# Graph network with two layers: who issues the first layer's loads of query blocks and destination rows

## Chip, cores, metric

The kernel runs on one core of a Trainium2 chip. The metric is the device time in microseconds, from the first instruction to the last.

## What is computed

There are 12,500 nodes of 128 features and 400,000 edges: `src` and `dst` are node numbers, sorted by `dst`. The first layer is an attention over edges, the second a weighted sum over edges:

```
q, k, v   = x @ Wq + bq, x @ Wk + bk, x @ Wv + bv
enc       = cos((node_vec[src] - edge_weight) * time_w + time_b)      # 32 columns
e         = concat(enc, edge_attr_64) @ We
alpha     = sum(q[dst] * (k[src] + e)) / 8          per head, 2 heads of 64
a         = softmax of alpha over the edges of one dst
x1        = layernorm(x + segment_sum((v[src] + e) * a, dst) + x @ Wskip + bskip)
out       = layernorm(x1 + segment_sum(edge_weight * x1[dst], src) @ W1.T + b1)
```

## The kernel before

**Tiles.** An edge tile has 128 edges, one to a partition (TILES = 3125), and a group has four tiles (G = 4). Nodes stand in NB = 98 blocks of 128. Since edges are sorted by destination, the first layer walks groups and blocks together: STEPS = 880 steps, each for one group and one block; a table made on the chip says which. Eight steps are a round (ROUND = 8, 110 rounds); a softmax over edges of one destination is carried on from round to round.

**One step of the first layer.** SP loads: the step's row of the edge table (`took`, for a step one round ahead), the edge attributes in two transfers (`feat`), the destination numbers of the group spread over 128 partitions (`node_row_of`), the block of queries (`qb`, 128 x 128), and for the round's max the destination numbers of the group in two partitions (`drow`). Each has a semaphore and a ring of slots, and SP waits for the slot's last reader before it issues. POOL gathers the 128 rows of `kv_scratch` for each of the four tiles by one indirect DMA each (`gather_stage`), and for every second step computes the time argument with two operations of its own (`arg_stage`). DVE, ACT and PE do the rest: sine, transposes, projection of the edge features, one-hot matrices, products and sums.

**One round.** `pen_stage` (DVE) and `gap_stage` (ACT) read `drow`, which has 16 partitions (step of the round times head) of 513 numbers; then two scans along edges, small transposes, and an exponential give the weights of the round.

**Order.** Every engine has its own instruction list, written by `at(i, k, (stage, ahead), ...)`: in iteration k of a loop that is unrolled over 16 steps, each engine runs its stages for the step `k + ahead`. Engines keep in step by semaphores alone. POOL's list for a step is the four gathers, and after those of an even step the `arg_stage` of the two steps before. ACT's list is `featc_stage` (15 ahead), `weigh_stage` (2 ahead), and at some steps the sine, the gap, the small copy and the exponentials.

**Before the first layer** the tables and projections are made. SP then dumps the walk table, waits for the dumps, and waits at last for `s_tab`, which DVE gives after a histogram that the second layer needs; only then does it begin the first loads. **The second layer** gathers nothing: POOL scatters rows with four indirect DMAs a step.

The loads in question, as SP issues them:

```python
wait(sp, s_qg, st.before(QS))
sp.dma_start(qb[:, r, :], q_d[bass.ds(blk * P, P), :]).then_inc(s_q[r], 16)
...
sp.dma_start(drow[n:n + 2, bass.ds(half, 1), :].rearrange("p k e -> p (k e)"), from_prev).then_inc(s_drow, 16)
```

Of the kernel before, what the change touches and what calls it, by code (L numbers as in the profile page):

```python
# [23 lines left out]
P = 128  # L24
G = 4
# [24 lines left out]
def build(nc, x, src, dst, attr, weight, node_vec, time_w, time_b, Wq, bq, Wk, bk, Wv, bv, We, Wskip, bskip, W1, b1, out):  # L50
# [36 lines left out]
    with ctx:  # L87
# [19 lines left out]
        tables_d = nc.dram_tensor("tables_scratch", (P, CHUNK * NCHUNKS, 4), F32).ap()  # L107
        walk_d = nc.dram_tensor("walk_scratch", (STEPS, 4), I32).ap()
        nodes_d = nc.dram_tensor("nodes_scratch", (1 + GROUPS * G * P,), F32).ap()

# [78 lines left out]
        pen = oh_all[0:ROWS, QS * G * P:QS * G * P + G * P + 1]  # L189
        gap, pm, ms = (oh_all[0:ROWS, (QS + j) * G * P + 1:(QS + j + 1) * G * P + 1] for j in (1, 2, 3))  # L190
        rel0 = sb("rel0", [P, 2, ROUND, G])
        alpha = sb("alpha", [P, 2, G, ROUND, HEADS])
# [130 lines left out]
        s_ex, s_wv, s_agg, s_acc = sem("s_ex"), sem("s_wv"), sem("s_agg"), sem("s_acc")  # L323
        s_wdump, s_steps = sem("s_wdump"), sem("s_steps")
        s_far = sem("s_far")
# [213 lines left out]
        def _(sp):  # L539
# [93 lines left out]

            def step_load(st, half, other, landed, formed, freed, rows, walked):
                k, r, n = st.k, st.k % QS, 2 * st.k
# [3 lines left out]
                row, rest, blk = within(row, E - P), within(rest, E - G * P), within(blk, NB - 1)  # L639
# [4 lines left out]
                from_prev = nodes_d[bass.ds(grp * G * P, G * P + 1)].rearrange("(a n) -> a n", a=1).to_broadcast([2, G * P + 1])  # L644
                wait(sp, s_feat, st.before(KS))
                sp.dma_start(feat[:, k, 0, TD:TD + MSG], attr[bass.ds(row, P), :]).then_inc(s_msg[k], 16)
                sp.dma_start(feat[:, k, 1:G, TD:TD + MSG],
                             attr[P:E, :][bass.ds(rest, (G - 1) * P), :].rearrange("(g p) c -> p g c", p=P)).then_inc(s_msg[k], 16)
                wait(sp, s_oht, st.before(QS))
                sp.dma_start(node_row_of[:, r, :], nodes_d[1:1 + GROUPS * G * P][bass.ds(grp * (G * P), G * P)].rearrange("(a n) -> a n", a=1)  # L650
                             .to_broadcast([P, G * P])).then_inc(s_bc[r], 16)
                wait(sp, s_qg, st.before(QS))
                sp.dma_start(qb[:, r, :], q_d[bass.ds(blk * P, P), :]).then_inc(s_q[r], 16)
                if k == 0:
                    wait(sp, s_pen, freed)
                    wait(sp, s_gap, freed)
                    wait(sp, s_drow, rows)
                if k % BATCH == BATCH - 1:
                    wait(sp, s_arg, SpStep(st.i, k + 1 + ROUND).batch() - VS // BATCH + 1)
                if k == ROUND - 1 and follows:  # L660
                    sp.wait_ge(s_steps, walked)
                sp.dma_start(drow[n:n + 2, bass.ds(half, 1), :].rearrange("p k e -> p (k e)"), from_prev).then_inc(s_drow, 16)

            def step_loads(i):
                half, other = parity(i), parity(i + 1)
                landed, formed, freed, rows, walked = (v if isinstance(i, int) else sp.compute_val(v) for v in (16 * (i + 1), i, i - 1, 16 * ROUND * i, 16 * (i + 2)))
                for k in range(ROUND):
                    step_load(SpStep(i, k), half, other, landed, formed, freed, rows, walked)

# [102 lines left out]
        def _(pool):  # L772
# [3 lines left out]
            for k in range(2):  # L776
                pool.wait_ge(s_nout[k], 48 * (FG // 2))

            def gather_stage(st):
# [289 lines left out]
        def _(act):  # L1069
# [43 lines left out]
            def sine_stage(st):  # L1113
# [3 lines left out]
                act.activation(enc, enc, ACT.Sin, bias=zero[:, :], scale=-2.0 * PI_BELOW).then_inc(s_enc, 1)  # L1117

            def gap_stage(st):

                n, par = st.round(), st.k // ROUND
                act.wait_ge(s_drow, 16 * ROUND * (n + 1))
# [114 lines left out]
        def _(dve):  # L1237
# [259 lines left out]
            def pen_stage(st):  # L1497

                n, par = st.round(), st.k // ROUND
                dve.wait_ge(s_drow, 16 * ROUND * (n + 1))  # L1500
# [367 lines left out]
```

## Time and profile before

| | us |
|---|---|
| median of 3 runs | 10751.44 (10747.43 to 10756.19) |
| the profiled execution, its own time | 10755.42 |
| its span | 10753.6 |
| first gather to last gather of the first layer | 337.5 to 5401.1 |

| engine | busy us | share of the span |
|---|---|---|
| PE | 8122.8 | 76% |
| DVE | 8496.5 | 79% |
| ACT | 4452.0 | 41% |
| POOL | 7663.0 | 71% |

The shares are means over stages with different limits, and POOL's leaves out the pauses between its DMA instructions. SP has no row, since issuing a DMA isn't counted as busy; its DMAs are seen as rows of "SPq". Busy time of a DMA_INDIRECT of POOL is the time in which POOL makes its descriptors, not the transfer.

### The profile page before, as it was taken

What the parts mean: (1) busy time and instruction counts of PE and PEld (TensorE: products, weight loads), DVE (VectorE), ACT (ScalarE), POOL (GpSimd) and SP (SyncE); (2) the same over time, 40 slices, a digit from 0 to 9 for tenths busy, and PEclk for the clock granted to TensorE, in tenths of its full rate; (3) what the DMA queues carried; (4) which work ended last, traced back from release to release, by engine and by line L of the source; (5) the groups of instructions that cost most, each with busy time, mean ns of one, the idle gap of its engine ahead of it and who ended that gap; (6) DMA issues with size and microseconds to landing.
All of it is one profiled execution on the core that took longest, in us unless ns stands there. A gap on an engine that the chain in (4) does not pass through costs nothing.

```text
span 10753.6 us, 265221 instructions
## 1 busy us (share of the span) xinstructions
PE 8122.8 (76%) x52864; PEld 7559.5 (70%) x52865; DVE 8496.5 (79%) x20487; ACT 4452.0 (41%) x18126; POOL 7663.0 (71%) x7644
## 2 busy tenths in 40 slices
PE   5577777777777777777747777888888888888755
PEld 2577677777777777777747777777777787787744
DVE  6788888888888888888885555788888878878756
ACT  1255555555555555555533333333333333333300
POOL 0577777777777777777737777777777777777700
PEclk8788888888888888888865555788888878878787
DMA  5566666666666666666622222455555545554443
GB/s 175 130 174 174 174 174 173 172 173 174 173 175 172 172 173 174 174 173 173 173 60 68 67 68 71 130 133 133 133 133 133 133 132 133 134 131 132 125 110 92
DMA packets 1646739, 1526.64 MB, mean 142 GB/s; under 512 B 796583, under 2 KB 1367619, under 8 KB 1646499
## 3 DMA queue, kind: packets, MB, share of 16 engines
q1 hardware_dynamic: 1374244, 848.34, 31.9%
q0 software_dynamic: 272384, 677.07, 22.3%
q8 instruction: 39, 0.64, 0.0%
q14 instruction: 72, 0.59, 0.0%
HBM read 1269.62 MB, written 254.87 MB: 142 GB/s over the span
## 4 chain that ended last, share of the span: by engine, by line
POOL 18%; issue 14%; DVE 5%; DMA 4%; PE 4%; DVEq 3%; ACT 1%; ACTq 1%; POOLq 0%; SPq 0%
POOL message_scratch L834 18%; DMA message_scratch<-ohT,idx 4%; PE bank L1035 2%; DVE y_all L1701 2%; DVEq L510 1%; DVE arena L1764 1%; DMA kve<-message_scratch 1%; PE bank L1024 1%; PE bank L1006 1%; DVEq L357 0%; ACT ohT L1203 0%; ACTq L510 0%; DVEq L1764 0%; DVE oh L1719 0%; ACT ohT L1204 0%
## 5 line engine op out<-in xcount | busy, mean ns | idle before, releaser
L785 POOL DMA_INDIRECT kv<-kv_scratch,arena x3520 | 3629.2, 1031 | 1357.1 <-issue 1256.6
L834 POOL DMA_INDIRECT message_scratch<-ohT,idx x3232 | 3623.6, 1121 | 1078.8 <-issue 920.6
L1035 PE MATMUL bank<-oh,kve 128*128 128x128 f32 x8640 | 1631.5, 347 | 762.9 <-DVE arena L1764 726.7
L1203 ACT ACTIVATE ohT<-bank,kv 128x128 f32<-128x128 f32 x3232 | 921.2, 368 | 2829.1 <-DMA message_scratch<-ohT,idx 2712.9
L1035 PEld LDWEIGHTS bank<-oh,kve 128*128 128x128 f32 x8640 | 1416.0, 242 | 954.2 <-DVE arena L1764 888.5
L1104 ACT ACTIVATE arena<-arena,weights 128x65 f32<-128x65 f32 x7040 | 1771.5, 337 | 2.7 <-PE bank L943 2.3
L1006 PE MATMUL bank<-ones,featT 98*128 98x1 f32 x6464 | 1117.4, 294 | 375.6 <-ACT kv L1187 284.3
L1006 PEld LDWEIGHTS bank<-ones,featT 98*128 98x128 f32 x6464 | 1095.5, 256 | 428.0 <-issue 382.4
L943 PE MATMUL bank<-arena,oh 128*128 128x130 f32 x7040 | 1224.6, 330 | 214.9 <-DVE acc L1605 209.2
L943 PEld LDWEIGHTS bank<-arena,oh 128*128 128x128 f32 x7040 | 1117.0, 240 | 273.0 <-issue 204.5
L1755 DVE TENSOR_TENSOR oh<-irow,kv 128x768 f32<-128x768 f32 x720 | 690.0, 958 | 715.7 <-PE bank L1035 676.3
L1024 PE MATMUL bank<-acc,oh 128*128 x6464 | 1247.3, 353 | 0.0
L1111 ACT ACTIVATE featT<-bank 96x512 f32<-96x512 f32 x880 | 520.6, 592 | 1705.6 <-PE bank L916 1699.7
L934 PE MATMUL bank<-arena,ohT 128*128 128x128 f32 x7040 | 1133.5, 315 | 0.0
L1024 PEld LDWEIGHTS bank<-acc,oh 128*128 128x128 f32 x6464 | 1091.6, 255 | 0.1
L934 PEld LDWEIGHTS bank<-arena,ohT 128*128 128x128 f32 x7040 | 1080.0, 234 | 0.4 <-issue 0.2
L924 PE MATMUL bank<-We,featT 96*128 96x128 f32 x7040 | 996.7, 288 | 0.7 <-ACT featT L1111 0.7
L924 PEld LDWEIGHTS bank<-We,featT 96*128 96x128 f32 x7040 | 931.8, 206 | 1.9 <-ACT featT L1111 1.1
L916 PE MATMUL bank<-ident,feat 128*96 128x128 f32 x3520 | 653.0, 317 | 333.9 <-ACT feat L1117 304.3
L1701 DVE TENSOR_TENSOR_SCAN y_all<-ones,y_all,kv 98x512 f32<-98x512 f32 x707 | 901.2, 1275 | 0.2
L916 PEld LDWEIGHTS bank<-ident,feat 128*96 128x96 f32 x3520 | 440.0, 143 | 392.6 <-ACT feat L1117 265.0
L1441 DVE TENSOR_TENSOR feat<-feat,brow 128x256 f32<-128x256 f32 x440 | 187.3, 426 | 637.4 <-POOL feat L799 637.4
(220 smaller groups left out, 12006.2 us busy)
## 6 DMA issues: line engine op xcount, KB each, us to landing
kve<-message_scratch SPq DMA_DIRECT2D x2160, 129.0 KB
kve<-nodes_scratch SPq DMA_DIRECT2D x880, 256.0 KB
feat<-in_edge_attr_dram SPq DMA_DIRECT2D x880, 96.0 KB
feat<-block_scratch SPq DMA_DIRECT2D x812, 98.0 KB
kv<-kv_scratch,arena POOLq DMA_INDIRECT x3520
arena<-q_scratch SPq DMA_DIRECT2D x880, 64.0 KB
message_scratch<-ohT,idx POOLq DMA_INDIRECT x3232
feat<-in_edge_attr_dram SPq DMA_DIRECT2D x880, 32.0 KB
```

Source lines behind the costliest of these rows:

```text
L785: pool.indirect_dma_start(kv[:, k, g, :], None, kv_d, bass.IndirectOffsetOnAxis(ap=took[:, j, g, 0:1].bitcast(I32), axis=0)).then_inc(s_ga ...
L834: pool.indirect_dma_start(msg_d, bass.IndirectOffsetOnAxis(ap=idx[:, k, g:g + 1], axis=0), sum_ring[:, k % RING1, g, :], None).then_inc(s_ ...
L916: op = pe.transpose(featT_ps[:, g * P:(g + 1) * P], feat[:, k, g, :], ident[:, :])
L924: op = pe.matmul(e_ps[st.k % 2][:, g * P:(g + 1) * P], featT[:, st.k % 2, g * P:(g + 1) * P], We1[:, :], start=True, stop=True)
L934: op = pe.matmul(q_ps[st.k % 2][:, g * P:(g + 1) * P], ohT[:, r, g * P:(g + 1) * P], qb[:, r, :], start=True, stop=True)
L943: op = pe.matmul(agg_ps[st.k % 2], oh[:, st.k % QS, g, :], wv[:, st.k % 2, g, :, :].rearrange("p h c -> p (h c)"), start=(g == 0), stop=(g ...
L1006: op = pe.matmul(banks[0][:, g:g + 1], found1[0:NB, st.k % 2, g * P:(g + 1) * P], ones[0:NB, 0:1], start=True, stop=True)
L1024: op = pe.matmul(banks[2 + st.k % 2][:, g * P:(g + 1) * P], oht1[:, st.k % RING1, g * P:(g + 1) * P], acc[:, bass.ds(places[g], C)], start ...
L1035: op = pe.matmul(banks[SEG_BANKS[sg.slot(BR)]][:, 0:P], mt[:, sg.slot(MT), a, 0:C], seg_oh[:, sg.slot(MT), a, :], start=(a == 0), stop=(a ...
L1104: op = act.activation(wv[:, st.k % 2, g, h, :], vR[:, st.k, g, h, :], ACT.Copy, scale=weights[:, st.k // ROUND, g, st.k % ROUND, h:h + 1])
L1203: act.activation(sum_ring[:, st.k % RING1, g, 0:C], banks[2 + st.k % 2][:, g * P:(g + 1) * P], ACT.Copy, scale=taken[:, st.k, g, 2:3])
L1701: dve.tensor_tensor_scan(ranks[0:NB, st.k % 2, :], ones[0:NB, 0:1].to_broadcast([NB, G * P]), in_blk[0:NB, st.k % 2, :], since, ALU.mult, ...
```

## The change

- The query block of a step is loaded by ACT (`q_load`, 16 steps ahead, after `featc_stage`), which reads the block's number from `blk_i` into a register, waits for the slot, and issues the DMA. SP no longer loads it.
- The destination rows of a round are no longer loaded by eight DMAs of SP of two partitions each. A table `windows_scratch` holds, one to a row, the 513 numbers of each group. Once a round, behind the gathers of its fifth step, POOL copies a column of 16 row numbers (`drow_at`), waits for its own copy, for `s_pen`, `s_gap`, `s_small` and the last such DMA, and gathers 16 rows with one indirect DMA into `drow`.
- The row numbers are made by DVE in the opening with four operations; the table is made by two DMAs of SP from HBM to HBM in the opening.
- SP's wait for `s_arg` stands between the two attribute loads of every second step, no longer ahead of the `drow` load; its waits for `s_qg`, `s_pen`, `s_gap` and `s_drow` go.
- POOL waits for `s_windows` and `s_drowi`, ACT for `s_tab`, `s_proj` and `s_nout`, before the first layer.

```diff
+            sp.dma_start(windows_d[:, 0:G * P - 1], nodes_d[0:GROUPS * G * P].rearrange("(g n) -> g n", n=G * P)[:, 0:G * P - 1]).then_inc(s_windows, 16)
+            sp.dma_start(windows_d[:, G * P - 1:G * P + 1],
+                         nodes_d[1:1 + GROUPS * G * P].rearrange("(g n) -> g n", n=G * P)[:, G * P - 2:G * P]).then_inc(s_windows, 16)
...
+                if k % BATCH == 0:
+                    wait(sp, s_arg, SpStep(st.i, k + BATCH + ROUND).batch() - VS // BATCH + 1)
+                if k == ROUND - 1 and follows:
+                    sp.wait_ge(s_steps, walked)
...
-                wait(sp, s_qg, st.before(QS))
-                sp.dma_start(qb[:, r, :], q_d[bass.ds(blk * P, P), :]).then_inc(s_q[r], 16)
-                if k == 0:
-                    wait(sp, s_pen, freed)
-                    wait(sp, s_gap, freed)
-                    wait(sp, s_drow, rows)
-                if k % BATCH == BATCH - 1:
-                    wait(sp, s_arg, SpStep(st.i, k + 1 + ROUND).batch() - VS // BATCH + 1)
-                if k == ROUND - 1 and follows:
-                    sp.wait_ge(s_steps, walked)
-                sp.dma_start(drow[n:n + 2, bass.ds(half, 1), :].rearrange("p k e -> p (k e)"), from_prev).then_inc(s_drow, 16)
...
+            def rows_stage(st):
+                n, par = st.round(), st.k // ROUND
+                wait(pool, s_drow, 16 * (n - 1))
+                pool.tensor_copy(drow_at[:, par:par + 1], drow_i[:, bass.ds(n, 1)]).then_inc(s_drowat, 1)
+                pool.wait_ge(s_drowat, n + 1)
+                wait(pool, s_pen, n - 1)
+                wait(pool, s_gap, n - 1)
+                wait(pool, s_small, n - 1)
+                pool.nop(nofuse=True)
+                pool.indirect_dma_start(drow[:, par, :], None, windows_d,
+                                        bass.IndirectOffsetOnAxis(ap=drow_at[:, par:par + 1], axis=0)).then_inc(s_drow, 16)
...
             def gathers(i):
                 for k in range(UNROLL0):
                     at(i, k, (gather_stage, 0))
+                    if k % ROUND == ROUND // 2:
+                        rows_stage(Step(i, k))
                     if k % BATCH == 0:
                         at(i, k, (arg_stage, -BATCH))
...
+            def q_load(st):
+                r = st.k % QS
+                blk = several(mybir.EngineType.Activation, blk_i[0:1, bass.ds(st.s, 1)], NB - 1)[0]
+                wait(act, s_qg, st.before(QS))
+                act.dma_start(qb[:, r, :], q_d[bass.ds(blk * P, P), :]).then_inc(s_q[r], 16)
...
-                    at(i, k, (featc_stage, 15), (weigh_stage, 2), *sines, *gaps, *exps, *smalls)
+                    at(i, k, (featc_stage, 15), (q_load, 16), (weigh_stage, 2), *sines, *gaps, *exps, *smalls)
...
+            dve.tensor_tensor(drow_sel[:, :], ident[0:ROWS, 0:ROWS:2], ident[0:ROWS, 1:ROWS:2], ALU.add).then_inc(s_drowi, 1)
+            by_round = late_row[0:ROWS, 0:STEPS].rearrange("p (n r) -> p n r", r=ROUND)
+            dve.wait_ge(s_drowi, 1)
+            dve.tensor_tensor(by_round, istep[0:ROWS, :].rearrange("p (n r) -> p n r", r=ROUND),
+                              drow_sel[:, :].unsqueeze(1).to_broadcast([ROWS, STEPS // ROUND, ROUND]), ALU.mult).then_inc(s_drowi, 1)
+            dve.wait_ge(s_drowi, 2)
+            dve.tensor_reduce(late_row[0:ROWS, STEPS:STEPS + STEPS // ROUND], by_round, AX.X, ALU.add).then_inc(s_drowi, 1)
+            dve.wait_ge(s_drowi, 3)
+            dve.tensor_copy(drow_i[:, :], late_row[0:ROWS, STEPS:STEPS + STEPS // ROUND]).then_inc(s_drowi, 1)
```

## Rows read from the trace of the kernel before

**Rows 1.** Stretches: us; busy PE, PEld, DVE, ACT, POOL; PEclk, DMA share, GB/s.

```profile
337.50:5401.00 5063.50, 3829.76 (x26798) 3650.37 (x26798) 4342.55 (x9961) 2802.08 (x8870) 3996.07 (x4397) 0.85 0.67 173
1000.00:5000.00 4000.00, 3049.06 (x21355) 2907.70 (x21356) 3451.28 (x7947) 2242.18 (x7119) 3157.59 (x3473) 0.85 0.67 173
5800.00:6500.00 700.00, 531.61 (x2546) 494.00 (x2546) 397.81 (x910) 241.46 (x1404) 544.53 (x511) 0.50 0.25 68
```

**Rows 2.** Groups of POOL, 1000 to 5000 us: busy, mean ns, idle before.

```profile
L785 POOL DMA_INDIRECT kv<-kv_scratch,arena x2779 | 2867.0, 1032 | 806.0 <-issue 728.9 <-DMA kv<-kv_scratch,arena 58.5 <-PE bank L916 12.2
L799 POOL TENSOR_TENSOR feat<-rel,wrow 128x256 f32<-128x256 f32 x347 | 213.3, 615 | 30.9 <-POOL rel L795 7.1
L795 POOL TENSOR_TENSOR rel<-kv,arena 128x8 f32<-128x8 f32 x347 | 77.8, 224 | 5.6
```

**Rows 3.** Waits of POOL, 1000 to 5000 us: total, times, longest.

```profile
POOL kv L785 <- issue: 728.9, 2503, 0.3
POOL kv L785 <- DMA kv<-kv_scratch,arena: 58.5, 192, 0.3
```

**Rows 4.** POOL in order of time, around one arg_stage.

```profile
3009.14 0.95 POOL L785 DMA_INDIRECT kv<-kv_scratch,arena  x1 [0.30 <-issue]
3010.11 0.22 POOL L795 TENSOR_TENSOR rel<-kv,arena 128x8 f32<-128x8 f32 x1
3010.49 0.61 POOL L799 TENSOR_TENSOR feat<-rel,wrow 128x256 f32<-128x256 f32 x1 [0.17 <-POOL rel L795]
3011.32 1.11 POOL L785 DMA_INDIRECT kv<-kv_scratch,arena  x1 [0.21 <-issue]
3012.73 0.95 POOL L785 DMA_INDIRECT kv<-kv_scratch,arena  x1 [0.30 <-issue]
```

**Rows 5.** The gathers by source line: ns, least, median, most.

```profile
L785 POOL DMA_INDIRECT kv<-kv_scratch,arena x3520: 942/946/1901, 337.5 to 5401.1; - x196
```

**Rows 6.** POOL in order of time, its shortest instructions.

```profile
0.22 0.10 POOL L1858 MEMSET const-float32-0.0<- 128x1 f32 x1 [0.22 <-issue]
0.82 0.13 POOL L773 IOTA icol_i<- 128x1 int32 x1 [0.40 <-POOLq L1858]
```

**Rows 7.** SP's issues of one step, and the first of the next.

```profile
3023.38 0.35 SPq L631 DMA_DIRECT2D arena<-tables_scratch  x1
3025.84 0.36 SPq L653 DMA_DIRECT2D arena<-q_scratch  x1
3026.42 0.31 SPq L662 DMA_DIRECT2D kve<-nodes_scratch  x1
3027.61 0.35 SPq L631 DMA_DIRECT2D arena<-tables_scratch  x1
```

**Rows 8.** Waits of SP's queue, 1000 to 5000 us.

```profile
SPq L653 <- PE bank L934: 961.0, 388, 6.4
```

**Rows 9.** Register loads and SP's query load by source line: ns, least, median, most.

```profile
L510 DVEq TENSOR_LOAD <-blk_i x880: 299/305/555, 444.2 to 5454.6; - x176
L653 SPq FUSED_REGOPS  x880: 46/57/62, 343.9 to 5408.0; - x176
L653 SPq DMA_DIRECT2D arena<-q_scratch x880: 345/356/993, 344.1 to 5408.1; - x176
```

**Rows 10.** Waits of ACT, 1000 to 5000 us.

```profile
ACT featT L1111 <- PE bank L916: 1345.4, 643, 6.0
```

**Rows 11.** SP's issues in the opening.

```profile
231.64 0.25 SPq L613 DMA_DIRECT2D walk_i<-walk_scratch  x1
334.75 7.46 SPq L631 DMA_DIRECT2D arena<-tables_scratch  x9
```

**Rows 12.** DVE in the opening, near the place of the four operations.

```profile
65.36 1.52 DVE L1299 TENSOR_REDUCE before<-acc 128x1 f32<-128x781 f32 x1
66.92 0.16 DVE L1301 TENSOR_TENSOR at_step<-before,icol 128x1 f32<-128x1 f32 x1
73.66 1.05 DVE L1312 TENSOR_TENSOR oh<-oh,feat 128x880 f32<-128x880 f32 x1
```

More of the change, by code:

```diff
@@ L108, in build @@
         walk_d = nc.dram_tensor("walk_scratch", (STEPS, 4), I32).ap()
+        windows_d = nc.dram_tensor("windows_scratch", (GROUPS, G * P + 1), F32).ap()
         nodes_d = nc.dram_tensor("nodes_scratch", (1 + GROUPS * G * P,), F32).ap()
@@ L190, in build @@
         gap, pm, ms = (oh_all[0:ROWS, (QS + j) * G * P + 1:(QS + j + 1) * G * P + 1] for j in (1, 2, 3))
+        drow_i, drow_sel = sb("drow_i", [ROWS, STEPS // ROUND], I32), sb("drow_sel", [ROWS, ROUND])
+        drow_at = sb("drow_at", [ROWS, 2], I32)
         rel0 = sb("rel0", [P, 2, ROUND, G])
@@ L323, in build @@
         s_ex, s_wv, s_agg, s_acc = sem("s_ex"), sem("s_wv"), sem("s_agg"), sem("s_acc")
-        s_wdump, s_steps = sem("s_wdump"), sem("s_steps")
+        s_wdump, s_steps, s_windows, s_drowi, s_drowat = sem("s_wdump"), sem("s_steps"), sem("s_windows"), sem("s_drowi"), sem("s_drowat")
         s_far = sem("s_far")
@@ L632, in took_load, with step_load @@
                              tables_d[:, bass.ds(grp * G, G), :]).then_inc(s_took[st.k], 16)
-            def step_load(st, half, other, landed, formed, freed, rows, walked):
-                k, r, n = st.k, st.k % QS, 2 * st.k
+            def step_load(st, half, other, landed, formed, walked):
+                k, r = st.k, st.k % QS
                 follows = exists(SpStep(st.i + 1, 0), STEPS)
@@ L638, in step_load @@
                 later, grp = within(later, GROUPS - 1), within(blk * -1 + st.s, GROUPS - 1)
-                row, rest, blk = within(row, E - P), within(rest, E - G * P), within(blk, NB - 1)
+                row, rest = within(row, E - P), within(rest, E - G * P)
                 if k == ROUND - 1 and follows:
@@ L643, in step_load @@
                     took_load(SpStep(st.i + 1, k), later, other, landed, formed)
-                from_prev = nodes_d[bass.ds(grp * G * P, G * P + 1)].rearrange("(a n) -> a n", a=1).to_broadcast([2, G * P + 1])
                 wait(sp, s_feat, st.before(KS))
                 sp.dma_start(feat[:, k, 0, TD:TD + MSG], attr[bass.ds(row, P), :]).then_inc(s_msg[k], 16)
+                if k % BATCH == 0:
+                    wait(sp, s_arg, SpStep(st.i, k + BATCH + ROUND).batch() - VS // BATCH + 1)
+                if k == ROUND - 1 and follows:
+                    sp.wait_ge(s_steps, walked)
                 sp.dma_start(feat[:, k, 1:G, TD:TD + MSG],
@@ L651, in step_load @@
                              .to_broadcast([P, G * P])).then_inc(s_bc[r], 16)
-                wait(sp, s_qg, st.before(QS))
-                sp.dma_start(qb[:, r, :], q_d[bass.ds(blk * P, P), :]).then_inc(s_q[r], 16)
-                if k == 0:
-                    wait(sp, s_pen, freed)
-                    wait(sp, s_gap, freed)
-                    wait(sp, s_drow, rows)
-                if k % BATCH == BATCH - 1:
-                    wait(sp, s_arg, SpStep(st.i, k + 1 + ROUND).batch() - VS // BATCH + 1)
-                if k == ROUND - 1 and follows:
-                    sp.wait_ge(s_steps, walked)
-                sp.dma_start(drow[n:n + 2, bass.ds(half, 1), :].rearrange("p k e -> p (k e)"), from_prev).then_inc(s_drow, 16)
             def step_loads(i):
                 half, other = parity(i), parity(i + 1)
-                landed, formed, freed, rows, walked = (v if isinstance(i, int) else sp.compute_val(v) for v in (16 * (i + 1), i, i - 1, 16 * ROUND * i, 16 * (i + 2)))
+                landed, formed, walked = (v if isinstance(i, int) else sp.compute_val(v) for v in (16 * (i + 1), i, 16 * (i + 2)))
                 for k in range(ROUND):
-                    step_load(SpStep(i, k), half, other, landed, formed, freed, rows, walked)
+                    step_load(SpStep(i, k), half, other, landed, formed, walked)
             for k in range(ROUND):
@@ L777, in _ @@
                 pool.wait_ge(s_nout[k], 48 * (FG // 2))
+            pool.wait_ge(s_drowi, 4)
+            pool.wait_ge(s_windows, 32)
+            def rows_stage(st):
[9 more added lines that the diff above has]
+                                        bass.IndirectOffsetOnAxis(ap=drow_at[:, par:par + 1], axis=0)).then_inc(s_drow, 16)
             def gather_stage(st):
@@ L1117, in sine_stage @@
                 act.activation(enc, enc, ACT.Sin, bias=zero[:, :], scale=-2.0 * PI_BELOW).then_inc(s_enc, 1)
+            def q_load(st):
[3 more added lines that the diff above has]
+                act.dma_start(qb[:, r, :], q_d[bass.ds(blk * P, P), :]).then_inc(s_q[r], 16)
             def gap_stage(st):
                 n, par = st.round(), st.k // ROUND
-                act.wait_ge(s_drow, 16 * ROUND * (n + 1))
+                act.wait_ge(s_drow, 16 * (n + 1))
                 wait(act, s_new, n)
@@ L1153, in body @@
                     exps = [(exp_stage, 3), (dropx_stage, 3)] if first_of(k, 3, ROUND) else []
-                    at(i, k, (featc_stage, 15), (weigh_stage, 2), *sines, *gaps, *exps, *smalls)
+                    at(i, k, (featc_stage, 15), (q_load, 16), (weigh_stage, 2), *sines, *gaps, *exps, *smalls)
+            act.wait_ge(s_tab, 2)
+            act.wait_ge(s_proj, NB)
+            for j in range(2):
+                act.wait_ge(s_nout[j], 48 * (FG // 2))
             act.wait_ge(s_const2, 1)
@@ L1499, in pen_stage @@
                 n, par = st.round(), st.k // ROUND
-                dve.wait_ge(s_drow, 16 * ROUND * (n + 1))
+                dve.wait_ge(s_drow, 16 * (n + 1))
                 wait(dve, s_bwd, n)
```

## Prediction

> **What bounds the kernel now.** The page's shares leave it open: DVE has 79% of the span and POOL 71%, so I read by stretch. From the first gather to the last the first layer takes 5063.5 us, nearly half of all, and all that the change moves inside a loop lies there. There, DVE is busy 86%, POOL 79%, PE 76%, ACT 55% [rows 1]. None is full, and busy time doesn't settle it. The groups of POOL and their idle time do. Between 1000 and 5000 us POOL is busy 2867.0 + 213.3 + 77.8 = 3158.1 us, and idle 806.0 + 30.9 + 5.6 = 842.5 us [rows 2]: together 4000.6 of 4000, so every microsecond of POOL is in these three groups. The reader should now ask whether the idle part is waiting. It isn't: the pauses before a gather are never longer than 0.3 us, whatever the view writes as releaser [rows 3], and the pause of 0.30 us stands behind each gather in order of time [rows 4]. It is the pace of POOL's own instructions. So POOL runs back to back, a step is 4000 / (2779 / 4) = 5.76 us, and the first layer lasts as long as POOL's list. The longest idle total on ACT (1345.4 us for PE) [rows 10] and SP's waits (961.0 us, at the query load, for PE's product that frees the slot) [rows 8] are slack of engines that are ahead or behind a full one.
>
> SP, which the change relieves, issues a step's six DMAs in 3027.61 - 3023.38 = 4.23 us [rows 7], against 5.76 us that POOL takes, and waits 961 us of 4000 besides. POOL never waits for the edge table that SP loads [rows 3].
>
> **Part 1: two loads a step leave SP.** Removed are some 0.6 us for the query block and 1.2 us for the rows (3026.42 - 3025.84, and 3027.61 - 3026.42, which holds the next step's register load) [rows 7]. SP had 1.5 us a step to spare. I count nothing: SP only comes earlier to its next wait, on a reader of a slot. The moved wait for `s_arg` is on POOL's past work, and POOL doesn't wait for the loads behind it. The cover is POOL's 5.76 us; if POOL were faster than 4.23 us a step, this would start to pay.
>
> **Part 2: the query load on ACT.** It issues a register load (0.305 us on DVE from the same table), register operations (0.057 us for SP), and the DMA (0.356 us) [rows 9]: 0.72 us a step, and some 1.0 us with pauses between them. Behind it in ACT's list stands `weigh_stage`, for which PE's sum waits. ACT is busy 2242.18 / 694.75 = 3.23 us a step [rows 1, 2]; 4.2 us are under 5.76. Its wait (`s_qg`, four steps back) is for a product that PE has in its list two iterations earlier, so it should be open. The cover is ACT's idle time of 2.5 us a step. I count nothing, and keep the loss of this cover as a rival.
>
> **Part 3: the rows on POOL.** Here each part lies on the list that sets the time, 110 times. In order:
> - the copy of 16 numbers: between 0.10 us (shortest memset) [rows 6] and 0.22 us (the 128x8 operation) [rows 2]; with a pause of 0.02 behind a gather (3009.14 + 0.95 to 3010.11) [rows 4]. I take 0.17 for both.
> - the wait for its own result: 0.17 us before L799, which waits for L795 in the same way [rows 4]. Three more waits, for consumers two rounds back, should be open, but they are taken in turn after the copy, and no row shows them. I take 0.2 for what the waits add.
> - the pause from there to the DMA: 0.21, as behind L799 [rows 4].
> - the DMA for 16 rows. No row has fewer than 128. The nearest is the gather: 0.942 at least, 1.901 at most [rows 5], 1.11 behind a compute instruction [rows 4]. From below only POOL's shortest instruction bounds it, 0.10 [rows 6]. I take 0.95, the short gather, since that is the nearest row in kind; it may well be less for an eighth of the rows.
> - behind it comes L795 in place of behind a gather: no change.
>
> Sum: 0.17 + 0.17 + 0.2 + 0.21 + 0.95 = 1.70; with 0.75 for the DMA it is 1.5. Between the nearest row and the bound below I take 1.5 us a round. 110 x 1.5 = 165 us. Ends: copy 0.12, DMA 0.10, pause 0.21, waits 0.05 give 0.48 us, or 53 us in all; copy 0.24, waits 0.17 + 0.6, pause 0.21, DMA 1.90 give 3.1 us, or 343 us.
>
> The rows are asked for at the gathers of the round's fifth step, while `pen_stage` comes eight steps ahead of DVE's step 0 of the round; DVE's lists deal in that iteration with features 14 and angles 16 steps ahead, which need gathers of later steps than the fifth. So the rows are there before they are read, and no new wait appears on DVE or ACT.
>
> The Trainium skill says on "Perfetto Trace Analysis", Optimization Strategies, that spreading DMAs over the engines that can issue them may help if descriptor generation is the bottleneck, that is, where an issuing engine's track is solid. The trace agrees on which track is solid, POOL's 4000.6 of 4000 us; by this rule the query load's move is harmless and the rows' move goes the wrong way, on to the solid track. It would leave the sum as it is if SP's track were open, and turn its sign only if SP's were the solid one.
>
> **Part 4: the opening.** DVE's four operations: one like L1312 (1.05), a reduction like L1299 (1.52), two like L1301 (0.16 each) [rows 12], 2.9 us and about 3.0 with pauses. They stand ahead of all that DVE does until `s_tab`, which the first loads wait for, so 3 us at most, 0 if node stores hide it. I take 3. The two DMAs of the table (1.6 MB) are issued where SP then waits from 231.9 to 334.75 us [rows 11]; at a tenth of the 173 GB/s that this chip moves in the loop [rows 1] they'd take 93 us. Hidden. The cover is 103 us of DVE's histogram. ACT's new waits are for things done by then.
>
> **Sum.** 165 + 3 = 168 us. The profiled execution took 10755.4 us, 1.8 around its span of 10753.6, and would be 10923; from the median of 10751.4 it is **10920 us**, 1.6% more. The second layer's list isn't touched.
>
> **Rivals.**
> - *ACT becomes the bound.* If the query load makes ACT's step longer than POOL's, every step pays. It decides from 2.5 us for the load. For it: the load stands ahead of `weigh_stage`, and ACT has waits of up to 6.0 us [rows 10] that bunch its work. Against: rows give 1.0 us. With a step of 6.2 us the layer takes 880 x 0.44 = 390 us more: 11140 us.
> - *Faster: shorter gathers.* Gathers take 1.032 us on average and 0.946 in the median [rows 2, 5]. If the excess is made by SP's transfers, fewer of them give something back. The most is 3520 x 0.086 = 303 us, which against 168 makes 10616 us. It decides from 0.048 us a gather. Against: in the second layer, where the DMA engines are busy 25% in place of 67%, a DMA_INDIRECT takes 544.53 / 511 = 1.066 us [rows 1], no less. And the same query blocks and rows are still moved.
> - *Nothing: the rows hide in POOL's pauses.* If copy and DMA fill pauses of 0.30 us or the DMA for 16 rows takes next to nothing, only the opening is left: 10754 us. Against: pauses stand before every instruction, also the new ones, and under 0.2 us a round is less than one short instruction and one pause.
> - *A late wait on POOL.* `s_pen`, `s_gap` or `s_small` of two rounds back could be late. It decides from more than a round (8 x 5.76 = 46 us) of lag between POOL and PE; POOL would then wait for the chain it feeds. A wait of 5 us a round gives 550 us more: 11470 us.
>
> **How the numbers follow.** 0.2% (21.5 us) is about what a measurement can tell from no change. Forecast (POOL's list longer by 0.48 to 3.1 us a round): 0.80. ACT's bound: 0.06. Late wait: 0.02. Faster: 0.06. Nothing: 0.06. Slower in all 0.88. The bounds of part 3 give 10804 to 11094 us; the middle of the priced terms is likelier than the ends, and the upper end asks for the longest gather each time, so the range goes to 11040 us above. Below, 10800 us takes in the lower bound. Beyond it lie the cases of nothing and faster (0.12), and above it 0.08.
>
> **What would show it.** A group DMA_INDIRECT drow x110 on POOL with 0.6 to 1.1 us each, a copy x110 of 0.10 to 0.22; gathers still at 1.03 us on average and 0.3 us of pause; the stretch from first to last gather 5063 + 165 = 5230 us; POOL's groups and pauses again sum to the stretch. SP's wait at the query load is gone, and SP waits elsewhere; ACT's busy time is unchanged and its idle time falls. The start of the gathers moves by 3 us or less. The prediction is wrong if gathers get shorter by 0.05 us, if pauses over 0.3 us show up before gathers (someone else bounds), or if the rows' DMA lasts far from 0.75 us.

## The result, and the profile after

The changed kernel takes 11021.52 us in the median of 8 runs (11011.46 to 11033.44), the kernel before 10754.91 in as many on the same chip (10747.43 to 10761.43). The ratio is 1.025, with a 95% interval of 1.0238 to 1.0261: slower, by 266.6 us. The forecast was 10920, range 10800 to 11040. The profiled execution took 11035.57 us, span 11033.7: it lies above all eight, so the two traces differ by a little more than the medians, 11033.7 - 10753.6 = 280.1 us.

Where those lie, by the source line of the gathers in the changed kernel (columns as in [rows 5]):

```profile
L798 POOL DMA_INDIRECT kv<-kv_scratch,arena x3520: 940/946/1898, 341.3 to 5678.8; - x196
```

The first gather starts 3.8 us later than in [rows 5], the stretch to the last start is 5337.5 us in place of 5063.6, 273.9 more, and 2.4 us are behind it. So the whole change is in the first layer. Is POOL still full there? The groups of POOL from 1000 to 5000 us in the changed kernel, to be laid beside [rows 2]:

```profile
L798 POOL DMA_INDIRECT kv<-kv_scratch,arena x2635 | 2734.8, 1038 | 801.0 <-issue 740.4 <-DMA kv<-kv_scratch,arena 51.8 <-PE bank L931 4.3
L812 POOL TENSOR_TENSOR feat<-rel,wrow 128x256 f32<-128x256 f32 x329 | 202.2, 614 | 29.3 <-POOL rel L808 6.8
L808 POOL TENSOR_TENSOR rel<-kv,arena 128x8 f32<-128x8 f32 x329 | 74.7, 227 | 5.4
L789 POOL DMA_INDIRECT kve<-windows_scratch,drow_at x82 | 71.9, 877 | 66.9 <-POOL drow_at L783 62.0 <-PE bank L931 4.9
L783 POOL COPY drow_at<-drow_i 16x1 int32 x82 | 14.5, 177 | 0.3
```

Busy 3098.1 and idle 902.9 make 4001.0 of 4000 us, now in five groups. That sum alone proves nothing, here or in the prediction: busy and idle time of any engine add up to the stretch (ACT in the kernel before, 2242.2 busy and 1757.8 idle, makes 4000.0 as well). What shows that POOL is full is the kind of its idle time: apart from the long pauses below, the pauses before gathers are never over 0.32 us. Gathers done in that time fell from 2779 to 2635. What a round costs more is seen in order of time (POOL in the changed kernel; start, us, and in brackets the pause before):

```profile
3034.49 0.95 POOL L798 DMA_INDIRECT kv<-kv_scratch,arena  x1 [0.30 <-issue]
3035.45 0.18 POOL L783 COPY drow_at<-drow_i 16x1 int32 x1
3036.44 0.88 POOL L789 DMA_INDIRECT kve<-windows_scratch,drow_at  x1 [0.82 <-POOL drow_at L783]
3037.33 0.24 POOL L808 TENSOR_TENSOR rel<-kv,arena 128x8 f32<-128x8 f32 x1
...
2967.27 0.94 POOL L798 DMA_INDIRECT kv<-kv_scratch,arena  x1 [1.60 <-issue]
...
3100.99 1.17 POOL L798 DMA_INDIRECT kv<-kv_scratch,arena  x1 [2.27 <-issue]
```

The reader should see two things. Copy, pause and DMA stand as forecast, but the pause is 0.82 us. And there are two pauses, of 1.60 and 2.27 us, of a kind that [rows 3] don't have: before, none in that stretch was over 0.3 (over the whole layer a single one is, 1.54 us before the very last gather). The waits of POOL, 1000 to 5000 us, tell both:

```profile
POOL kv L798 <- issue: 740.4, 2420, 2.3
POOL kve L789 <- POOL drow_at L783: 62.0, 76, 0.8
```

The groups of POOL over the whole span of the changed kernel, and the page's row of the gathers before:

```profile
L798 POOL DMA_INDIRECT kv<-kv_scratch,arena x3520 | 3649.1, 1037 | 1405.8 <-issue 1322.8 <-DMA kv<-kv_scratch,arena 69.5 <-PE bank L931 5.5
...
L789 POOL DMA_INDIRECT kve<-windows_scratch,drow_at x110 | 96.5, 877 | 89.8 <-POOL drow_at L783 84.1 <-PE bank L931 5.7
```

```profile
L785 POOL DMA_INDIRECT kv<-kv_scratch,arena x3520 | 3629.2, 1031 | 1357.1 <-issue 1256.6
```

The idle time of these two rows holds the one long wait for the first gather too, which belongs to the opening. First the changed kernel, then the one before:

```profile
341.33 1.12 POOL L798 DMA_INDIRECT kv<-kv_scratch,arena  x1 [339.57 <-issue]
```

```profile
337.49 1.12 POOL L785 DMA_INDIRECT kv<-kv_scratch,arena  x1 [335.73 <-issue]
```

Without it the pauses before gathers are 1405.8 - 339.6 = 1066.2 us and 1357.1 - 335.7 = 1021.4. From these rows, and the two operations of `arg_stage` added up to the last gather, the 273.9 us come apart:

| part of the stretch | us |
|---|---|
| copies, 110 x 0.18 | 19.5 |
| pauses before the rows' DMA (0.816 each) | 89.8 |
| the rows' DMAs (0.877 each) | 96.5 |
| gathers longer, 3649.1 - 3629.2 | 19.9 |
| pauses before gathers, 1066.2 - 1021.4 | 44.8 |
| the two operations of `arg_stage` and the pauses before them | 3.2 |
| sum | 273.7 |

Of the 44.8, 42.6 are what 26 long pauses have over the usual 0.30: 13 of 1.60 us and 13 of 2.28, one of each for every 256 gathers (8 rounds).

SP has its wait elsewhere, as expected. The waits of SP's queue, 1000 to 5000 us, in the changed kernel ([rows 8] had 961.0 us at the query load, for PE):

```profile
SPq L659 <- DVE ohT L1500: 1539.3, 512, 6.2
SPq L360 <- DVE rel L1523: 387.3, 82, 4.8
```

It waits more than before, for readers of slots that run at POOL's pace. ACT's longest total fell from the 1345.4 us of [rows 10] to 1061.3; its query load now stands in part of that time; the waits of ACT in the same stretch:

```profile
ACT featT L1126 <- PE bank L931: 1061.3, 548, 5.7
```

### The profile page after: what moved, and what is told of

Same layout as the page of the kernel before. It is cut to its first block and busy times, and to the rows that moved or that the text cites. A ratio compares the mean times of both kernels' runs of the same rounds, so it can differ in the third digit from the quotient of the medians.

```text
span 11033.7 us, 264574 instructions
## 1 busy us (share of the span) xinstructions
PE 8153.1 (74%) x52864; PEld 7584.0 (69%) x52865; DVE 8491.3 (77%) x20491; ACT 4595.2 (42%) x18126; POOL 7798.2 (71%) x7864
## 5 line engine op out<-in xcount | busy, mean ns | idle before, releaser
L798 POOL DMA_INDIRECT kv<-kv_scratch,arena x3520 | 3649.1, 1037 | 1405.8 <-issue 1322.8
L958 PE MATMUL bank<-arena,oh 128*128 128x130 f32 x7040 | 1191.4, 324 | 165.9 <-DVE acc L1640 158.2
L958 PEld LDWEIGHTS bank<-arena,oh 128*128 128x128 f32 x7040 | 1085.6, 234 | 217.6 <-issue 128.3
L939 PE MATMUL bank<-We,featT 96*128 96x128 f32 x7040 | 1033.4, 295 | 9.2 <-ACT featT L1126 9.2
L939 PEld LDWEIGHTS bank<-We,featT 96*128 96x128 f32 x7040 | 975.0, 214 | 15.3 <-ACT featT L1126 14.9
```

The source lines that it names most:

```text
L798: pool.indirect_dma_start(kv[:, k, g, :], None, kv_d, bass.IndirectOffsetOnAxis(ap=took[:, j, g, 0:1].bitcast(I32), axis=0)).then_inc(s_ga ...
L939: op = pe.matmul(e_ps[st.k % 2][:, g * P:(g + 1) * P], featT[:, st.k % 2, g * P:(g + 1) * P], We1[:, :], start=True, stop=True)
L958: op = pe.matmul(agg_ps[st.k % 2], oh[:, st.k % QS, g, :], wv[:, st.k % 2, g, :, :].rearrange("p h c -> p (h c)"), start=(g == 0), stop=(g ...
```

## Experiments

Ratios are to the kernel before on the same chip. No kernel leaves work out.

### The parts alone

**Query load alone on ACT.** In the kernel before, `q_load` and its waits in the opening are added, and SP's load of `qb` goes:

```diff
-                wait(sp, s_qg, st.before(QS))
-                sp.dma_start(qb[:, r, :], q_d[bass.ds(blk * P, P), :]).then_inc(s_q[r], 16)
...
-                    at(i, k, (featc_stage, 15), (weigh_stage, 2), *sines, *gaps, *exps, *smalls)
+                    at(i, k, (featc_stage, 15), (q_load, 16), (weigh_stage, 2), *sines, *gaps, *exps, *smalls)
```

> The kernel before with the query load alone moved from SP to ACT (five loads a step stay on SP). Theory (the first layer lasts as long as POOL's instruction list, and neither SP nor ACT bounds it): 10755 us, within 20 of before; POOL's pauses before gathers stay at 0.30 us and the gathers at 1.03 us. Rival (the query load burdens ACT and delays the other engines): 10775 to 10850 us. Rival (SP's load is felt): under 10735 us.

Measured: 10765.17 us (10751.01 to 10775.32), ratio 1.0014 (1.0005 to 1.0024). POOL's groups, 1000 to 5000 us, begin with

```profile
L783 POOL DMA_INDIRECT kv<-kv_scratch,arena x2768 | 2871.1, 1037 | 801.9 <-issue 710.8 <-DMA kv<-kv_scratch,arena 80.5 <-PE bank L914 4.3
```

The pauses before gathers are again never over 0.3 us. Freeing SP of a sixth of its loads gives nothing and ACT doesn't become the bound. A gather is 5 ns longer than the 1032 of [rows 2]; 3520 times 5 are 18 us, and the medians differ by 17.

**Rows alone on POOL.** In the changed kernel the query load goes back from ACT to SP (the diff above, turned round).

> The changed kernel with the query load put back on SP, the rows of destinations still by POOL. Theory (all of the loss is POOL's rows: copy 0.20, pause 0.82, DMA 0.88 us a round make 1.9 us, 110 rounds 209 us, plus 26 pauses of 1.6 to 2.3 us before gathers, 41 us, gathers 5 ns longer, 20 us, start 4 us): 11020 us, as the changed kernel. Rival (ACT's load has a part in it): 10960 us or less.

Measured: 11003.56 us (10994.88 to 11009.04), 1.0236 (1.0219 to 1.0253). POOL's groups of the new instructions, 1000 to 5000 us:

```profile
L791 POOL DMA_INDIRECT kve<-windows_scratch,drow_at x82 | 71.9, 877 | 66.9 <-POOL drow_at L785 62.9 <-PE bank L933 4.1
L785 POOL COPY drow_at<-drow_i 16x1 int32 x82 | 14.5, 177 | 0.3
```

The same durations, the same 26 long pauses (before the same gathers), and gathers back at 1.032 us. So the rows on POOL carry nearly all of the loss (2.36 of 2.5%), the query load on ACT the rest.

**Both loads on ACT.** The kernel before, where ACT issues the query block and the two partitions of rows for each step; SP begins four loads a step as in the change, and POOL's list is untouched:

```diff
+                n, p, grp = st.round(), 2 * (st.k % ROUND), within(blk * -1 + st.s, GROUPS - 1)
+                if st.k % ROUND == 0:
+                    wait(act, s_pen, n - 1)
+                    wait(act, s_gap, n - 1)
+                    wait(act, s_small, n - 1)
+                    wait(act, s_drow, 16 * ROUND * n)
+                act.dma_start(drow[p:p + 2, st.k // ROUND, :],
+                              nodes_d[bass.ds(grp * G * P, G * P + 1)].rearrange("(a n) -> a n", a=1).to_broadcast([2, G * P + 1])).then_inc(s_drow, 16)
```

> The kernel before with both loads, the query block and the two partitions of rows, moved to ACT at every step: SP begins four loads a step, POOL's list is that of before. Theory (SP's relief is worth nothing while POOL is full, and ACT's idle time of 2.5 us a step covers two loads of together some 1.5 us): 10755 us, within 20. Rival (SP's relief is worth something that POOL's rows hide in the changed kernel): under 10735 us. Rival (ACT is pushed to the bound by the second load): over 10800 us.

Measured: 10756.38 us (10749.56 to 10761.01), 1.0007 (0.9998 to 1.0017). POOL's gathers, 1000 to 5000 us, with pauses never over 0.3 us:

```profile
L778 POOL DMA_INDIRECT kv<-kv_scratch,arena x2771 | 2870.3, 1036 | 803.4 <-issue 716.0 <-DMA kv<-kv_scratch,arena 78.6 <-PE bank L909 2.4
```

Relieving SP of as many loads as the change does, without a word to POOL, changes nothing that can be measured. Even two DMAs a step fit into ACT's idle time.

### The price of the rows on POOL

**The copy by ACT.** In the changed kernel ACT makes `drow_at`, 23 steps ahead, so that POOL finds it done; POOL keeps its three waits for consumers and the DMA:

```diff
-                wait(pool, s_drow, 16 * (n - 1))
-                pool.tensor_copy(drow_at[:, par:par + 1], drow_i[:, bass.ds(n, 1)]).then_inc(s_drowat, 1)
...
+            def drowat_stage(st):
+                n, par = st.round(), st.k // ROUND
+                wait(act, s_drow, 16 * (n - 1))
+                act.activation(drow_at[:, par:par + 1], drow_i[:, bass.ds(n, 1)], ACT.Copy).then_inc(s_drowat, 1)
```

> The changed kernel, with the copy of the 16 row numbers made by ACT a round and more earlier in place of by POOL. POOL only waits and issues the DMA. Theory (the pause of 0.82 us is POOL's instruction fetch side standing behind its own copy, then catching up with waits and the DMA): copy and pause (1.0 us) turn into the usual pause of 0.30 us, 0.7 us a round less, 77 us less: 10945 us. Rival (the pause belongs to an indirect DMA whose kind differs from the last, or to its waits): only the copy's 0.2 us goes, 22 us less: 11000 us.

Measured: 10935.76 us (10935.38 to 10948.58), 1.0178 (1.0161 to 1.0195): 187.6 us over the kernel before in place of 266.6, 79 less, where 77 were expected. POOL's group and its waits, 1000 to 5000 us:

```profile
L787 POOL DMA_INDIRECT kve<-windows_scratch,drow_at x84 | 71.6, 853 | 25.6 <-issue 25.6
```

```profile
POOL kv L796 <- issue: 756.8, 2457, 2.3
POOL kve L787 <- issue: 25.6, 84, 0.3
```

The pause falls from 0.82 us to the 0.305 that stands before any gather. So the excess of 0.5 us goes with the copy on POOL. The three waits for consumers are still there, so none of them is late. How the 0.5 us divide isn't shown: with the copy gone, POOL has nothing to wait for ahead of those three waits either, so they may be over before the gather is; behind its own copy they may cost time of their own. The long pauses stay (the longest 2.3 us), so they don't come from the copy.

**A spare DMA of 16 rows, and one of 112.** The changed kernel, with one more indirect DMA a round behind the rows' own, into a tile that nobody reads:

```diff
+                wait(pool, s_spare, 16 * n)
+                pool.nop(nofuse=True)
+                pool.indirect_dma_start(spare[0:16, :], None, q_d,
+                                        bass.IndirectOffsetOnAxis(ap=icol_i[0:16, 0:1], axis=0)).then_inc(s_spare, 16)
```

> The changed kernel with one more indirect DMA of POOL a round, of 16 rows, into a tile nobody reads, right behind the rows' DMA. Its price: 0.88 us and a pause of 0.30 us, 1.18 us a round, 130 us. Theory for the long pauses of 1.6 and 2.3 us (they come from descriptors of 16 rows shifting the gathers of 128 rows against a ring; with 16 a round they come in a pattern of 8 rounds): with 32 a round the pattern repeats after 4 rounds, 128 gathers. 11150 us and another 0 to 40. Rival (they come from the length of the loop's code): the pattern stays one of 8 rounds, or moves without a relation to 4.

> As the run with a spare DMA of 16 rows, but of 112 rows, so that the two short DMAs of a round make 128 rows together. Same number of instructions of POOL. Theory of the ring: a round moves 33 times 128 rows, gathers stay in step with the ring, and no pause over 0.4 us is left before gathers: 30 to 40 us less than it would be otherwise; the spare DMA itself about 0.94 us in place of 0.88: 11120 us. Rival (code length): the same long pauses as with 16 rows, and a time a few us over that run.

Measured: 11155.24 us (11142.65 to 11159.90), 1.0375 (1.0357 to 1.0392), with 16 rows, and 11136.61 (11127.48 to 11143.12), 1.0357 (1.0340 to 1.0374), with 112. The spare's group over the whole span, first in the kernel with 16 rows, then in that with 112:

```profile
L795 POOL DMA_INDIRECT spare<-q_scratch,icol_i x110 | 93.9, 853 | 46.0 <-issue 46.0
```

```profile
L795 POOL DMA_INDIRECT spare<-q_scratch,icol_i x110 | 102.3, 930 | 33.7 <-issue 33.4 <-PE bank L937 0.3
```

Sixteen rows cost 0.853 us, 112 rows 0.930, 128 rows 0.946 (the median gather): 0.8 ns for each row more, on some 0.84 (an estimate, from 0.853 less 16 x 0.8 ns). The 16 rows of 513 numbers cost 0.853 too once the copy isn't ahead of them (the run above), so between 128 and 513 numbers the length of a row doesn't show. An eighth of the rows is nowhere near an eighth of the price.

The pair had a second end. If the long pauses were a ring of descriptors that runs into its end each 8 rounds at the place of a partly filled step, 128 rows a round in place of 16 would have taken them away. They stayed: 16 of about 1.6 us (and one of 0.78) with 112 rows, 15 of 2.35 with 16, in both two before gathers every 13 rounds in place of two every 8. That theory of mine fell. With 16 rows there is a third in each 13 rounds, before the spare DMA itself, 8 in all (1000 to 5000 us: total, times, longest):

```profile
POOL spare L795 <- issue: 34.0, 81, 1.9
```

So the period is the same with 16 and with 112 rows, and changes with the number of DMAs in a round, but number and length of the pauses do depend on the rows: over the usual 0.30 they come to 43.0 us with 16 rows and 20.8 with 112. So the kernel with more rows is the faster one, by 18.6 us: 22.2 us less of such pauses and 3.7 less for gathers, against 8.4 more for the spare DMA. More these runs don't show.

### POOL's list made shorter

**The product by ACT.** If POOL bounds, taking its 0.615 us product (every second step) away must pay in full. The kernel before, with the 128x256 product as eight scaled copies of 32 columns on ACT:

```diff
-                pool.wait_ge(s_rel, st.batch() + 1)
-                wait(pool, s_feat, st.s + BATCH - KS)
-                pool.tensor_tensor(encodings(st), rel[:, r, :].unsqueeze(2).to_broadcast([P, BATCH * G, TD]),
-                                   wrow[:, :].unsqueeze(1).to_broadcast([P, BATCH * G, TD]), ALU.mult).then_inc(s_arg, 1)
...
+            def mult_stage(st):
+                k, r = st.k % KS, st.k // BATCH % 2
+                act.wait_ge(s_rel, st.batch() + 1)
+                wait(act, s_feat, st.s + BATCH - KS)
+                for j in range(BATCH):
+                    for g in range(G):
+                        op = act.activation(feat[:, k + j, g, 0:TD], wrow[:, :], ACT.Copy, scale=rel[:, r, j * G + g:j * G + g + 1])
+                op.then_inc(s_arg, 1)
```

> The kernel before with the product of time difference and time_w (POOL's L799, 0.61 us every second step) made by ACT as eight scaled copies of 32 columns. Theory (the first layer is as long as POOL's list): 0.61 us and 0.08 us of pause less every two steps, 440 times, 304 us less: 10450 us. If DVE, busy 4.9 us of 5.76 a step, takes over as the bound before that, 10500 to 10600 us. Rival (POOL only looks full, since something else paces its gathers): 10755 us.

Measured: 10559.51 us (10551.32 to 10567.79), 0.9826 (0.9809 to 0.9842). POOL's groups, 1000 to 5000 us:

```profile
L785 POOL DMA_INDIRECT kv<-kv_scratch,arena x2886 | 2980.5, 1033 | 826.3 <-issue 799.3 <-DMA kv<-kv_scratch,arena 22.9 <-DVE kve L1465 2.6
L795 POOL TENSOR_TENSOR rel<-kv,arena 128x8 f32<-128x8 f32 x361 | 188.3, 522 | 6.2
```

The longest total among POOL's waits:

```profile
POOL kv L785 <- issue: 799.3, 2789, 0.3
```

Faster, as the theory of a full POOL has it; the rival's 10755 fell. The time lies in the range that was given for DVE as the bound, but POOL still waits for nobody: no pause is over 0.32 us. Some 110 us of the expected gain are missing, and the row of the difference has them: the 128x8 difference takes 0.522 us here, not 0.224 [rows 2]; over the whole layer it averages 0.507, and 440 x 0.283 = 124 us. Why it does is seen beside DVE. POOL, then DVE, in order of time in this kernel:

```profile
3109.88 0.94 POOL L785 DMA_INDIRECT kv<-kv_scratch,arena  x1 [0.30 <-issue]
3110.83 1.39 POOL L795 TENSOR_TENSOR rel<-kv,arena 128x8 f32<-128x8 f32 x1
3112.38 1.70 POOL L785 DMA_INDIRECT kv<-kv_scratch,arena  x1 [0.16 <-issue]
```

```profile
3110.57 1.20 DVE L1518 TENSOR_TENSOR_SCAN oh<-oh,bank 16x512 f32<-16x512 f32 x1
3111.70 0.45 DVE L1472 TENSOR_SCALAR ohT<-kve,arena 128x512 f32<-128x512 f32 x1
3112.08 1.22 DVE L1525 TENSOR_TENSOR_SCAN oh<-oh 16x512 f32<-16x512 f32 x1
```

The difference lasts 1.39 us where it starts during DVE's first scan, and the gather that starts during the second lasts 1.70. Of 361 differences between 1000 and 5000 us, the 65 that meet no DVE instruction average 0.223 us. The 64 that meet both scans last 0.95 to 1.67 us, 1.39 on average, and wherever they start, they end at one place: 0.44 to 0.45 us behind the end of the first scan, which is 0.07 behind the end of the TENSOR_SCALAR and only 0.14 after the second scan began. So it isn't the second scan that holds them, but the first or the TENSOR_SCALAR behind it; which of the two isn't shown. Another 13 start 0.9 us into the second scan, end 0.013 behind its end, and last 0.30 on average. In the kernel before the difference meets no scan in that stretch.

The Trainium skill says on "SBUF — State Buffer", Who interferes with whom, that a DVE instruction with two inputs in SBUF contends with a GpSimd instruction that reads SBUF. The second scan has both inputs in SBUF, the difference reads there too, and the 13 that end with it agree. The large delays of the 64 lie elsewhere: the first scan has one of its inputs in PSUM (`bank`).

**The same with the change.** The changed kernel with the same diff:

> The changed kernel with the same product on ACT. Theory (POOL's list is still the bound): 270 us over the kernel before with the product on ACT, about 10720 us. If another engine has become the bound, the rows on POOL are partly hidden and the difference of the two is under 150 us; if SP at 4.2 us a step or its waits had become the bound, the change would even gain.

Measured: 10745.52 us (10734.35 to 10752.94), 0.9995 (0.9985 to 1.0004), or 186 us over the run above, where the change alone costs 267. The long pauses are gone without exception, as POOL's waits show, 1000 to 5000 us:

```profile
POOL kv L798 <- issue: 789.2, 2746, 0.3
```

That is 43 of the 81 us that the change costs less here. The 128x8 operation averages 0.404 us in place of the 0.507 without the change (45 us over 440), and gathers became 4 ns shorter where they had become 6 ns longer (34 us); against that the rows' DMA grew to 1.138 us and its copy to 0.283 (40 us). 43 + 45 + 34 - 40 = 82. The price of the change isn't a constant: it moves with what the other engines do beside it.

**POOL left with gathers only.** The kernel before, product on ACT as above, and the difference on DVE, 18 steps ahead:

```diff
+            def diff_stage(st):
+                k, r = st.k % KS, st.k // BATCH % 2
+                for j in range(BATCH):
+                    dve.wait_ge(s_gather[k + j], 16 * G * (UNROLL0 // KS * st.i + st.k // KS + 1))
+                wait(dve, s_arg, st.batch() - 1)
+                dve.tensor_tensor(rel[:, r, :].rearrange("p (s g) -> p s g", g=G), kv[:, k:k + BATCH, :, 2 * C],
+                                  took[:, st.k:st.k + BATCH, :, 2], ALU.subtract).then_inc(s_rel, 1)
```

> The kernel before with the product on ACT, and also the time difference (POOL's L795) made by DVE, so that POOL's list in the first layer is gathers alone. Theory (POOL's list sets the pace until another engine's list is as long): a step is 4 x (1.03 + 0.305) = 5.34 us, less if the longer gathers behind compute instructions go too (4 x 1.25 = 5.0), 880 steps 4400 to 4700 us against 4870 with the product alone on ACT, so 10100 to 10400 us. DVE had 4.9 us of work a step and 0.1 more here, so it takes over at about 5.2 us: 10270 us is the likeliest. Rival (DVE is the bound already with the product on ACT): 10560 us or more.

Measured: 10418.42 us (10414.77 to 10423.34), 0.9686 (0.9670 to 0.9703), the fastest kernel of the study, 3.1% under the kernel before. It is 18 us above the 10400 that was expected at most: gathers still take 1.037 us on average, though none stands behind a compute instruction of POOL any more. Its POOL groups and its stretch, 1000 to 5000 us (columns as in [rows 2] and [rows 1]):

```profile
L785 POOL DMA_INDIRECT kv<-kv_scratch,arena x2982 | 3092.4, 1037 | 909.0 <-issue 884.3 <-DVE kve L1461 24.7
```

```profile
1000.00:5000.00 4000.00, 3225.38 (x22890) 3004.97 (x22890) 3681.83 (x8890) 2995.99 (x10613) 3091.33 (x2982) 0.88 0.72 186
```

POOL has a single group, and no pause in it is over 0.32 us; a step is 4000 / (2982 / 4) = 5.37 us. DVE is busy 92% now.

**The same with the change.**

> The changed kernel with the same two edits. Theory: if POOL's list is still the bound, the rows cost what they do on POOL, 2.0 us a round or 210 to 220 us over the run without the change; if DVE has taken over, part of it is hidden, and the difference is under 150 us. The long pauses of 1.6 and 2.3 us, which stand behind POOL's product in every run so far that has them, don't come.

Measured: 10652.48 us (10645.83 to 10659.14), 0.9901 (0.9884 to 0.9917): the change costs 234 us on this kernel too, again without a long pause. 210 to 220 us were expected with POOL as the bound, and under 150 with DVE. The rows' DMA takes 1.041 us, the copy 0.513, the pause 0.816.

## Why the prediction was right, and which terms were not

**POOL bounds, and its list is the layer's length: right.** The proof isn't that its groups add up to 4000 us, which any engine's do, but that its pauses are of fixed length, and the experiments: taking work off it pays (1.7 and 3.1%), putting work on it costs, and taking loads off SP is worth nothing.

**Part 1, SP's relief at nothing: right.** Shown by the kernel with both loads on ACT (1.0007). SP's 4.23 us of issues lay under 5.76, and what it gained it waits for now.

**Part 2, the query load at nothing: nearly.** ACT had room. PE's waits for ACT's `feat` grew from 226.7 to 306.7 us (1000 to 5000 us), and none of it reached POOL, but gathers became 5 ns longer, 20 us in all; with the query load alone on ACT the kernel is 0.14% slower. Why a gather is longer isn't shown. What makes some gathers long is seen, though. The longest gather of a round in the changed kernel, and DVE beside it:

```profile
3044.89 1.89 POOL L798 DMA_INDIRECT kv<-kv_scratch,arena  x1 [0.30 <-issue]
```

```profile
3044.38 1.20 DVE L1546 TENSOR_TENSOR_SCAN oh<-oh,bank 16x512 f32<-16x512 f32 x1
3045.51 0.45 DVE L1500 TENSOR_SCALAR ohT<-kve,arena 128x512 f32<-128x512 f32 x1
3045.88 1.20 DVE L1553 TENSOR_TENSOR_SCAN oh<-oh 16x512 f32<-16x512 f32 x1
```

Each gather that meets both scans is like this: in the kernel before 87 of them between 1000 and 5000 us, one a round, average 1.882 us against a median of 0.946. That makes 81 of the 238 us that the 2779 gathers there have over the median. So a third of the excess goes with DVE's scans. Gathers that meet no DVE instruction are all short: 136 of them before, 0.945 us on average and none over 0.949, and 174 after, with the same two figures. So the excess lies on gathers that meet DVE's work, before and after. A moved load can shift POOL against DVE by little; that the 5 ns are such a shift is a guess.

**Part 3, the rows at 1.5 us a round: the step was right, and the size too small.** It measured 0.177 + 0.816 + 0.877 = 1.87 us, or 205.8 us in place of 165. Term by term: the copy at 0.17 was right. What stands between copy and DMA was put at 0.17 + 0.2 + 0.21 = 0.58 and is 0.816, 26 us more over 110 rounds. With the copy on ACT 0.305 is left; whether the rest is the wait for POOL's own result or the three open waits taken behind it, as I split it, no run shows. The DMA was first put at the nearest row, 0.95, and then lowered to 0.75 for its eighth of the rows; it is 0.877, 14 us more. The lowering had no row behind it. Left alone, the rows' own sum of 1.70 would have been 9% off, not 20.

**Not priced: 26 long pauses, 42.6 us.** The text named pauses over 0.3 us as a sign that someone else bounds. That reading was too narrow: they are there, and POOL bounds all the same. They stand before the same gathers in the three kernels that have the rows' DMA and POOL's product and no spare DMA, though these differ in time by up to 86 us, which speaks against another engine as their cause. They come with the rows' DMA on POOL (gone in the kernels with the loads on ACT), don't need its copy, get fewer and shorter but don't go away when a round's rows are filled to 128, and are absent in both kernels where POOL has no product. Their cause stays open.

**Part 4, 3 us for the opening: right.** The gathers start 3.8 us later. Single starts scatter by some us (337.1 in the kernel with the rows alone on POOL, which has the same opening, against 337.5 before); in the mean the first gather starts at 338.9 us in the seven kernels with the new opening and at 334.8 in the five without. The two table DMAs cost nothing beyond that.

The sum: 112 us are missing between the forecast of 168 and 280.1. They are 41 for the rows, 43 for the long pauses, 20 for longer gathers, 2 for other pauses before gathers, 3 on POOL's two operations, 0.8 in the opening and 2.4 behind the stretch.

So direction and mechanism were right, and the size only in part: 63 us came from long pauses and longer gathers, which the prediction put at nothing, and the total lies in the range because the range was wide above. Its ends, 10804 and 11094, leave out the 3 us of the opening.

**The rivals.** *ACT becomes the bound* fell: 0.14% with the query load, 0.07% with both loads on it. *Shorter gathers* fell: they didn't shorten with fewer transfers of SP; what lengthens them is in large part DVE beside them. *Nothing* fell: the rows fit into no pause. *A late wait on POOL* fell too: the pause before the rows' DMA goes to 0.305 once the copy is elsewhere, with the three waits in place. The rule of the Trainium skill that I weighed, which stands in "Perfetto Trace Analysis" under DMA Optimizations, agrees with the runs as far as this: loads taken off SP, whose list was open, gave nothing, and one put on POOL, whose list was solid, cost its whole price.

## What to carry to other kernels

Look at the single pauses of each engine over the stretch that matters: where they are all the engine's own pace and none is a wait, that list is the length of the stretch, and relieving another engine counts only as far as it disturbs the full one less. Price an instruction on it with its pause and with what stands between it and a predecessor whose result it needs, and take the nearest row for the DMA as it is: here a load of an eighth of the rows cost nine tenths. And look for what can leave the full list before moving more on to it; here two small operations moved to ACT and DVE gave 3.1%.

## What the runs showed of the hardware

- An indirect DMA costs POOL nearly the same for 16 to 128 rows: 0.853 to 0.877 us for 16, 0.930 for 112, 0.946 for 128. The Trainium skill says on "DMA: Bandwidth & Descriptors", Anatomy of one DMA, that many descriptors can be emitted before the incremental cost shows; these runs agree.
- Between two DMA instructions of POOL lie 0.30 us, but 0.82 between a copy of POOL and the DMA that uses its result.
- The same 128x8 operation of POOL takes 0.22 us alone and 0.95 to 1.67 where it meets both scans of DVE, and then ends 0.07 us behind the TENSOR_SCALAR that follows the first scan; a gather takes 0.946 in the median and 1.88 where it meets both in the kernel before. A gather beside no DVE instruction is never over 0.949 there.
- Pauses of 1.60 and 2.28 us on POOL, one pair every 8 rounds, once the rows' DMA is in its list. With a spare DMA as well, two before gathers every 13 rounds (1.6 us with 112 rows, 2.35 with 16), and with 16 rows a third before the spare DMA. None where POOL had no product.
